# Folded attention values made in the first stream's bank between two of its iterations, and every engine's order set anew

### What does this kernel compute?

```python
# x, ctx: 4 batches of 256 tokens, D = 128
# layer 0, attention part (slots = layernorm(x))
Pn = rmsnorm(P, input_norm_w); k_proj = Pn @ Wk.T; v_proj = Pn @ Wv.T
for _ in range(3):
    q_proj = rmsnorm(slots, slot_norm_w) @ Wq.T
    attn = softmax(q_proj @ k_proj.T * SCALE, axis=-2)
    attn = attn / (attn.sum(-1, keepdims=True) + EPS)
    slots = gru_cell(attn @ v_proj, slots, wih, whh, bih, bhh)
x = x + tanh(g_xattn[0]) * slots
x = x + tanh(g_ffn[0]) * top2_of_8_experts(layernorm(x))            # one 128x128 matrix each
# layer 1, attention part: one head of 64, tiled 16 times in front of Wo
v = ctx @ Wv + bv
attn = softmax((layernorm(x) @ Wq + bq) @ (ctx @ Wk + bk).T / sqrt(64))
x = x + tanh(g_xattn[1]) * (tile(attn @ v, 16) @ Wo + bo)
x = x + tanh(g_ffn[1]) * top2_of_8_gelu_experts(layernorm(x))      # 128 -> 512 -> 128 each
```

### What does the change do?

The two products of folded_values go to SC(0) in place of GB(0), once stream 0's candidate input of iteration 2 has been read; the third hidden product of stream 0, which writes SC(0), waits until the bias row has been read. GpSimd scales bo by the gate (scale_bias), and VectorE makes the out bias in one step instead of two. All four engines' written-out orders are new; many steps move by a few places, above all those of the first 100 us.

```diff
+            def scale_bias():
+                pool.wait_ge(ld_bc, 32)
+                pool.wait_ge(tg_ready, 1)
+                pool.tensor_scalar(bias_row[:, :], bo_bc[:, :], tg[:, 1:2], None, ALU.mult).then_inc(bo_scaled, 1)
...
             def folded_values():
                 act.wait_ge(wvo_ps, 1)
-                act.activation(wvo[:, :], GB(0)[:, 0:D], ACT.Copy).then_inc(wvo_ready, 1)
+                act.activation(wvo[:, :], SC(0)[:, 0:D], ACT.Copy).then_inc(wvo_ready, 1)
...
             def out_bias_():
                 dve.wait_ge(wvo_ready, 1)
-                dve.wait_ge(ld_bc, 32)
-                link(dve.tensor_tensor(bias_row[:, :], GB(0)[:, D:2 * D], bo_bc[:, :], ALU.add))
-                dve.tensor_scalar(out_bias[:, :], bias_row[:, :], tg[:, 1:2], None, ALU.mult).then_inc(ob_ready, 1)
+                dve.wait_ge(bo_scaled, 1)
+                dve.scalar_tensor_tensor(out_bias[:, :], SC(0)[:, D:2 * D], tg[:, 1:2], bias_row[:, :],
+                                         ALU.mult, ALU.add).then_inc(ob_ready, 1)
...
# TensorE, hidden(s, i)
+                if s == 0 and i == 3:
+                    pe.wait_ge(ob_ready, 1)
                 slots_there(s, i)
...
# TensorE, folded_values()
-                pe.wait_ge(dve_done[0], DVE_AT["m1"])
-                pe.matmul(GB(0)[:, 0:D], wT1[:, 0, :], wo1[:, 0, :], start=True, stop=True)
-                pe.matmul(GB(0)[:, D:2 * D], vec[0:DH, R_BV:R_BV + 1].to_broadcast([DH, P]), wo1[:, 0, :],
+
+                pe.wait_ge(dve_done[0], DVE_AT["cand_in", 2])
+                pe.matmul(SC(0)[:, 0:D], wT1[:, 0, :], wo1[:, 0, :], start=True, stop=True)
+                pe.matmul(SC(0)[:, D:2 * D], vec[0:DH, R_BV:R_BV + 1].to_broadcast([DH, P]), wo1[:, 0, :],
                           start=True, stop=True).then_inc(wvo_ps, 1)
...
# TensorE's order around the folded values
-            state_gates(2, 2); slot_tokens(0); update_columns(1, 3); updates(2, 2); folded_values()
-            update_gates(1, 3); attn_keys(0); candidate(1, 3); attn_values(0); norm_columns(0, 1)
...
+            update_gates(1, 2); candidate(1, 2); update_columns(3, 1); update_gates(2, 1); folded_values()
+            candidate(2, 1); update_gates(3, 1); candidate(3, 1); hidden(1, 3); mean_squares(1, 3); hidden(0, 3)
...
# GpSimd's order
-            center_tokens(0); first_slot_rstd(1); split_up(0); split_down(0); slot_rstd(0, 2); split_up(1); we0_high()
-            slot_rstd(1, 2); we0_low(); fold_wo(); split_down(1); center_tokens(2); split_up(2); slot_rstd(0, 3)
...
+            center_tokens(2); center_tokens(1); first_slot_rstd(1); split_up(0); split_down(0); context_rstd(1)
+            gate_low(); scale_bias(); slot_rstd(0, 2); slot_rstd(1, 2); split_up(1); half_gate(); fold_wo()
...
# TensorE's order at the start of the large experts
-            candidate(3, 3); up(0); router(0); up(1); slot_tokens(2); up(2); attn_keys(2); slot_tokens(3); down(0)
...
+            update_columns(3, 3); norm_columns(0, 3); update_gates(3, 3); norm_columns(1, 3); slot_tokens(2)
+            candidate(3, 3); attn_keys(2); up(0); attn_values(2); up(1); router(0); norm_columns(2, 1); up(2); down(0)
```

More of the change, by code:

```diff
@@ L232, in flamingo_gated_two_layer_kernel @@
         wos_step, we0_high_ready, we0_ready = sem("wos_step"), sem("we0_high_ready"), sem("we0_ready")
-        wvo_ps, wvo_ready, ob_ready = sem("wvo_ps"), sem("wvo_ready"), sem("ob_ready")
+        wvo_ps, wvo_ready, ob_ready, bo_scaled = (sem(n) for n in ("wvo_ps", "wvo_ready", "ob_ready", "bo_scaled"))
         up_high, up_split, down_high, down_split = (sem(n) for n in ("up_high", "up_split", "down_high", "down_split"))
@@ L542, in _ @@
[L542 to L546, removed]
@@ new lines, in _ @@
+            gate_low(); scale_bias(); slot_rstd(0, 2); slot_rstd(1, 2); split_up(1); half_gate(); fold_wo()
+            split_down(1); split_up(2); split_down(2); slot_rstd(1, 3); split_up(3); slot_rstd(0, 3); slot_rstd(2, 2)
+            split_down(3); split_up(4); slot_rstd(3, 2); we0_high(); split_down(4); we0_low(); split_up(5)
+            split_down(5); norm_rstd(0, 1); split_up(6); route_scale(0); route_weights(0); route_gates(0)
+            norm_rstd(1, 1); slot_rstd(2, 3); route_scale(1); route_weights(1); route_gates(1); sum_experts(0, 0)
@@ new lines, in _ @@
+            sum_experts(0, 1); sum_experts(1, 0); sum_experts(1, 1); norm_rstd(0, 2); slot_rstd(3, 3); norm_rstd(1, 2)
+            norm_rstd(0, 3); norm_rstd(1, 3); norm_rstd(3, 1); norm_rstd(2, 1); route_scale(2); route_weights(2)
+            route_gates(2); split_down(6); sum_experts(2, 0); route_scale(3); route_weights(3); route_gates(3)
+            add_output(1); sum_experts(2, 1); sum_experts(3, 0); sum_experts(3, 1); norm_rstd(2, 2); norm_rstd(3, 2)
+            add_output(2); add_output(3); split_up(7); split_down(7); add_output(4); norm_rstd(2, 3); norm_rstd(3, 3)
@@ L552, in _ @@
+            add_output(5); add_output(6)
         @block.scalar
@@ L766, in _ @@
-            update_gate(2, 3); candidate(2, 3); update_gate(3, 3); candidate(3, 3)
-            for n in range(0, 4):
+            context_columns(0); context_squares(0); slot_keys(0); input_weights(); state_weights(); first_slots(1)
+            value_gates(); first_slots(0); hidden(1, 1); hidden(0, 1); vectors(); rstd_rows(1, 1); rstd_rows(0, 1)
+            context_columns(1); exps(1, 1); exps(0, 1); attn_weights(); slot_values(0, 1); slot_values(1, 1)
+            slot_keys(1); first_slots(2); context_squares(1); attn_key_weights(); update_columns(0, 1); hidden(2, 1)
@@ new lines, in _ @@
+            update_columns(1, 1); rstd_rows(2, 1); first_slots(3); gates(); reset_gate(0, 1); reset_gate(1, 1)
+            update_gate(0, 1); candidate(0, 1); gate_high(); hidden(3, 1); update_gate(1, 1); candidate(1, 1)
+            rstd_rows(3, 1); squares(0, 2); squares(1, 2); hidden(0, 2); hidden(1, 2); exps(2, 1); rstd_rows(0, 2)
+            exps(3, 1); rstd_rows(1, 2); slot_values(2, 1); exps(0, 2); slot_values(0, 2); exps(1, 2)
+            slot_values(1, 2); update_columns(0, 2); slot_values(3, 1); update_columns(2, 1); reset_gate(0, 2)
@@ new lines, in _ @@
+            update_columns(1, 2); update_gate(0, 2); reset_gate(1, 2); update_columns(3, 1); update_gate(1, 2)
+            candidate(1, 2); reset_gate(2, 1); candidate(0, 2); folded_values(); squares(1, 3); reset_gate(3, 1)
+            update_gate(2, 1); squares(0, 3); hidden(1, 3); candidate(2, 1); rstd_rows(1, 3); hidden(0, 3)
+            update_gate(3, 1); candidate(3, 1); squares(2, 2); exps(1, 3); rstd_rows(0, 3); slot_values(1, 3)
+            hidden(2, 2); rstd_rows(2, 2); exps(0, 3); squares(3, 2); slot_values(0, 3); update_columns(1, 3)
@@ new lines, in _ @@
+            exps(2, 2); hidden(3, 2); reset_gate(1, 3); slot_values(2, 2); rstd_rows(3, 2); update_columns(0, 3)
+            exps(3, 2); update_gate(1, 3); reset_gate(0, 3); update_columns(2, 2); candidate(1, 3); update_gate(0, 3)
+            candidate(0, 3); reset_gate(2, 2); update_gate(2, 2); slot_values(3, 2); candidate(2, 2); attn_keys(0)
+            norm_high(0, 1); squares(2, 3); route_tanh(0); attn_keys(1); update_columns(3, 2); norm_high(1, 1)
+            reset_gate(3, 2); scale_experts(0, 0); route_tanh(1); hidden(2, 3); update_gate(3, 2); candidate(3, 2)
@@ new lines, in _ @@
+            scale_experts(0, 1); scale_experts(1, 0); rstd_rows(2, 3); squares(3, 3); scale_experts(1, 1); exps(2, 3)
+            slot_values(2, 3); hidden(3, 3); normalise(0, 2); query_columns(0); rstd_rows(3, 3); update_columns(2, 3)
+            normalise(1, 2); attn_exps(0); query_columns(1); reset_gate(2, 3); weight_columns(0); exps(3, 3)
+            attn_exps(1); slot_values(3, 3); update_gate(2, 3); weight_columns(1); load_gelu(); candidate(2, 3)
+            update_columns(3, 3); normalise(0, 3); norm_high(0, 3); normalise(1, 3); reset_gate(3, 3); norm_high(1, 3)
@@ L768, in _ @@
+            attn_keys(2); update_gate(3, 3); candidate(3, 3)
+            for n in range(0, 3):
                 gelu(n)
-            attn_keys(2); router_tanh(0); gelu(4); attn_keys(3); norm_high(2, 1); gelu(5); gelu(6); norm_high(3, 1)
-            route_tanh(2); gelu(7); gelu(8); route_tanh(3); scale_experts(2, 0); gelu(9); scale_experts(3, 0)
-            gelu(10); scale_experts(2, 1); gelu(11); gelu(12); scale_experts(3, 1)
+            router_tanh(0); attn_keys(3); norm_high(2, 1); gelu(3); gelu(4); norm_high(3, 1); gelu(5); gelu(6)
@@ L772, in _ @@
+            route_tanh(2); gelu(7); scale_experts(2, 0); gelu(8); route_tanh(3); gelu(9); gelu(10)
+            scale_experts(2, 1); scale_experts(3, 0); gelu(11); gelu(12); scale_experts(3, 1)
             for n in range(13, 16):
                 gelu(n)
[L774 to L777, removed]
@@ L778, in _ @@
-            normalise(3, 3); gelu(27); normalise(2, 3); norm_high(3, 3); gelu(28); norm_high(2, 3)
```

(115 more changed lines are left out.)

108 lines of the change are left out of this document (10 added, 98 removed).

### What did one profiled run look like?

The page is one execution under the profiler, slowest core; times in us unless marked ns, Lnnn a source line. Parts: engine busy times, 40 slices in busy tenths (PEclk is TensorE's granted clock), DMA queues, the critical chain, the costliest instruction groups (busy, mean ns, idle before and its releaser), DMA issues.

```text
span 212.9 us, 3686 instructions
## 1 busy us (share of the span) xinstructions
PE 202.1 (95%) x1095; PEld 167.1 (78%) x1095; DVE 165.8 (78%) x544; ACT 168.0 (79%) x406; POOL 94.0 (44%) x140
## 2 busy tenths in 40 slices
PE   7899999999999988988999999969999999999993
PEld 6577888998999857866788888758778888888882
DVE  2638875988899999689698998837887868776874
ACT  3398796987974778879668899898988888999990
POOL 4655699999996874110024944881230300000000
PEclk9999999999999999999999999999999999999999
DMA  4797320032241000000005300300000323410001
GB/s 128 200 181 211 98 75 1 11 93 99 59 143 49 2 0 3 2 0 3 0 16 184 102 3 0 99 0 0 3 0 0 116 84 80 122 45 5 0 3 49
DMA packets 15353, 12.07 MB, mean 57 GB/s; under 512 B 1694, under 2 KB 12246, under 8 KB 15334
## 3 DMA queue, kind: packets, MB, share of 16 engines
q1 hardware_dynamic: 15334, 11.84, 19.5%
HBM read 11.28 MB, written 0.56 MB: 56 GB/s over the span
## 4 chain that ended last, share of the span: by engine, by line
PE 80%; DVE 9%; ACT 6%; issue 3%; ACTq 0%; POOL 0%; DVEq 0%; POOLq 0%
PE PS L1493 18%; PE PS L1198 9%; PE PS L1200 8%; PE PS L1199 8%; PE PS L1193 6%; PE PS L1324 5%; PE PS L1299 4%; PE PS L1284 2%; PE PS L1316 2%; PE PS L1317 2%; PE PS L1436 2%; PE PS L1334 2%; PE PS L1336 1%; PE PS L1335 1%; PE PS L1310 1%
## 5 line engine op out<-in xcount | busy, mean ns | idle before, releaser
L1069 DVE TENSOR_TENSOR hl<-c_tok,hh 128x512 fp32r<-128x512 f32 x63 | 44.8, 713 | 16.4 <-ACT c_tok L730 15.6
L727 ACT ACTIVATE hh<-PS,vec 128x512 fp32r<-128x512 f32 x63 | 43.6, 692 | 10.5 <-PE PS L1200 6.3
L730 ACT ACTIVATE c_tok<-PS,vec 128x512 f32<-128x512 f32 x63 | 43.3, 688 | 0.0
L1198 PE MATMUL PS<-xh,w1h 128*128 128x512 f32 x64 | 26.1, 407 | 2.5 <-ACT c_tok L730 1.8
L496 POOL TENSOR_TENSOR rs<-ve,neg_half 128x2 f32<-128x2 f32 x12 | 10.3, 860 | 36.4 <-DVE ve L945 36.2
L1200 PE MATMUL PS<-xh,w1l 128*128 128x512 f32 x64 | 25.2, 393 | 0.0
L1199 PE MATMUL PS<-xl,w1h 128*128 128x512 f32 x64 | 25.2, 393 | 0.0
L1493 PE MATMUL PS<-hh,w2h 128*128 128x512 f32 x60 | 24.6, 410 | 0.0
L1493 PE MATMUL PS<-hh,w2l 128*128 128x512 f32 x60 | 23.9, 398 | 0.0
L1493 PE MATMUL PS<-hl,w2h 128*128 128x512 f32 x60 | 23.7, 394 | 0.0
L1198 PEld LDWEIGHTS PS<-xh,w1h 128*128 128x128 f32 x64 | 12.0, 188 | 5.4 <-ACT c_tok L730 2.0
(11 more groups left out here) (260 smaller groups left out, 551.1 us busy)
## 6 DMA issues: line engine op xcount, KB each, us to landing
wbc<-gates_dram SPq DMA_DIRECT2D x16, 256.0 KB, 3.4
w1r<-in_L_ffn_W SPq DMA_DIRECT2D x8, 256.0 KB, 2.7
w2r<-in_L_ffn_W SPq DMA_DIRECT2D x8, 256.0 KB, 2.9
x_tok<-in_x SPq DMA_DIRECT2D x2, 256.0 KB, 3.3
c_tok<-in_ctx SPq DMA_DIRECT2D x2, 256.0 KB, 3.7
late<-in_L_xattn_Wo SPq DMA_DIRECT2D x1, 512.0 KB, 6.1
wbc<-in_L_ffn_We SPq DMA_DIRECT2D x1, 512.0 KB, 6.2
out_x<-pn_tok SPq DMA_DIRECT2D x1, 256.0 KB, 3.5
```

The costliest lines, as they stand in the source:

```text
L727: act.activation(hh[n % NH][:, :], up_bank(n), ACT.Gelu, bias=b)
L730: act.activation(hx[n % 2], up_bank(n), ACT.Gelu, bias=b).then_inc(gelu_ready, 1)
L1069: dve.tensor_tensor(hl[n % NH][:, :], hx[n % 2], hh[n % NH][:, :].bitcast(f32), ALU.subtract).then_inc(hl_ready, 1)
L1198: pe.matmul(bank, xhi, whi, start=True, stop=False)
```

### How long did it take before?

| | us |
|---|---|
| time, median of 3 runs | 214.77 (212.86 to 214.81) |
| the profiled execution's own time | 214.7 |
| its span | 212.9 |
| TensorE (PE) busy | 202.1 |
| ScalarE (ACT) busy | 168.0 |
| VectorE (DVE) busy | 165.8 |
| GpSimd (POOL) busy | 94.0 |

### What was expected?

Limits: four streams' handoffs around TensorE to about 60 us, VectorE from 60 to 80 us, TensorE and ScalarE together after about 97 us. Sum: 214.8 - 0.9 + 0.3 - 0.7 = 213.5 us, range 210.5 to 216.8 us.

### What happened to the run time?

The edit cost 1.9% of the run time.

| | before | after |
|---|---|---|
| time, median | 214.70 us (212.86 to 214.81, 4 runs) | 218.17 us (215.96 to 220.32, 4 runs) |
| ratio | 1 | 1.0186, 95% interval 1.0129 to 1.0243 |
| span of the traced execution | 212.9 us | 214.1 us |
| TensorE / ScalarE / VectorE / GpSimd busy | 202.1 / 168.0 / 165.8 / 94.0 | 201.9 / 169.6 / 167.3 / 96.3 |

The kernel became slower. The four executions after had spans of 214.1, 215.7, 216.8 and 218.4 us with mean granted TensorE clocks of 1.000, 0.992, 0.984 and 0.984. The traced one is the shortest, with the clock up throughout, so its trace lacks part of the slowdown. The ratios in this text leave out executions over 1.5% longer than the fastest of the same kernel, such as the longest one here (220.32 us), and so need not equal the ratio of the medians.

A forecast was written before the change was run, and what follows sets the result against it.

The forecast's parts named there:

- the gain of 0.7 us forecast for the new orders: TensorE from 70 to 80 us, busy 9.07 us of 10: the new orders were to close 0.7 us of the gap.
- The fold leaves VectorE's and TensorE's full stretch and saves 0.9 us: Busy stretch: 0.6 us off VectorE and 0.63 us off TensorE's chain, partly overlapping, so 0.9 us saved.
- Stream 0's wait for the bias costs 0.3 us: TensorE's third iteration of stream 0 waits until values and bias are copied out; 0.3 us given back.
- Wo is folded in time: GpSimd's folding of Wo, 5.06 us ending at 39.2 us before, was expected in time despite earlier work standing behind it.
- The new orders let streams 2 and 3 finish sooner before the large experts: Ahead of the feed-forward stage, streams 2 and 3 were to finish sooner; no separate size given.
- The way to the other side: Streams 0 and 1 wait together, feed-forward starts 2.5 us later: 217 us; chance of slower by over 1% 0.18.
- The base of 214.8 us: Time of the whole kernel before the change, from which the forecast's terms were added and subtracted.

### Why was the prediction wrong?

The forecast was 213.5 us in a range of 210.5 to 216.8 us, with a chance of 0.18 for slower by over 1%. The median was 218.17 us against 214.70 us.

The step that failed is the gain of 0.7 us forecast for the new orders: they cost 2.5 to 3.3 us with TensorE's clock up, and more where it fell.

**The main cause is the new orders, not the moved fold** (the two products that make the folded attention values and their bias row). With the folded values moved and the orders of before, the kernel took 213.63 us against 213.15 us (ratio 1.0015, interval 0.9975 to 1.0056). With the new orders and the move it took 217.89 us against 213.03 us on the same chip. These 4.86 us between the medians fall into two parts:

- **About 2 us are TensorE's clock.** The new orders leave TensorE waiting 1.5 us at 81 us and 1.7 us at 94 us, where it was busy 2.12 and 2.32 us of 4 us. In some executions the granted clock then fell from 2.4 to 1.2 GHz, and four products that take 1.10 us took 2.04 us. With 24 unused products put into the two waits, the clock stayed at 0.997 or more in every execution and the median fell by 2.28 us, from 217.89 to 215.61 us. The changed kernel's own eight executions say the same: 215.96 and 216.37 us at a mean clock of 1.000, 217.41 and 217.63 us at 0.992, 218.38 and 218.71 us at 0.984. The last two, 219.95 and 220.32 us, are at 0.984 as well; their further 1.6 us fit a longer start, as the kernel before has in some executions, but neither was traced.
- **2.5 to 3.3 us are the order itself.** This much is left over the kernel before with the waits filled (215.61 against 213.15 us) and in the two executions at a mean clock of 1.000 (215.96 and 216.37 us). With the waits filled the large experts start 3.0 us later (97.9 instead of 94.9 us) and need 0.5 us less from there (115.8 instead of 116.3 us). That stage is not to blame: with the old orders back in it, behind the new front and with the waits filled, the kernel took 216.65 us, not less.

Why the new front is longer is seen in the traces, and was not isolated by a run. The old orders let stream 0 lead: its last slots were ready at 56.2 us and stream 1's at 63.6 us, so the small experts of stream 0 filled VectorE while stream 1 iterated. In the new orders both were ready at 63.4 and 64.0 us; VectorE was busy 6.67 us from 50 to 60 us instead of 8.99 us, with a wait of 1.24 us for ScalarE where its longest had been 0.40 us, and then had the work of both streams at once. TensorE's two long waits come in stretches in which VectorE is busy 3.86 and 3.52 us of 4 us. An exchange of the two streams in iteration 3 left both together, ready at 63.5 and 64.8 us, and took 219.75 us; so it is not the rank of stream 0 behind stream 1 that costs. That their coming together costs is the explanation that fits, but it is argued: no run kept stream 0 early with the other new orders, and which engine's order does the harm was not tested.

The steps of the prediction in turn:

- *The fold leaves VectorE's and TensorE's full stretch and saves 0.9 us.* The steps moved as said (0.34 us of VectorE at 44.8 us instead of 0.59 us at 61 us), but the saving was mis-sized: the move alone gave 213.63 against 213.15 us, no gain. Both kernels have a shorter and a longer group of executions, apart by what happens in the first 10 us, and in either group the kernel with the move was about 0.5 us longer (213.31 to 213.70 against 212.79 to 213.32 us, 215.16 to 215.44 against 214.63 to 214.90 us). The likely reason is that the same products now stand earlier on a TensorE that is just as full there (9.96 us of the 10 us from 40 us before the change).
- *Stream 0's wait for the bias costs 0.3 us.* The wait is that of TensorE's third hidden product, which must let the bias be read first. In the new orders no such wait showed. In the old orders, with the bias step placed late, it was 1.50 us and the kernel took 215.93 us.
- *Wo is folded in time.* Right: the folding ended at 37.9 us, the products ran at 42.2 us.
- *The new orders close 0.7 us of gaps.* This step failed, and it decided the result. Gaps of 0.93 us in one window were read as slack to be won; the new orders closed that one (70 to 80 us: 10.00 us busy) and opened larger ones: 1.11 us from 60 to 70 us, and the waits of 1.5 and 1.7 us from 80 us on. That an order is new says nothing of its sign.
- *The new orders let streams 2 and 3 finish sooner before the large experts.* This was wrong too: stream 2's third slots start at 96.5 us instead of 96.4 us, and stream 3's only at 102.5 us, where the shorter execution of before had both made by 97.1 us.
- *The way to the other side: pairing streams 0 and 1 makes both wait together and the large experts start 2.5 us later, 217 us.* The pairing and the slip (3.0 to 3.5 us with the clock up) came out; the wait for the bias had no part in it. It was given too small a chance, and the fall of the clock, which makes a gap cost more than its length, was missing. The slip was added to a base of 214.8 us that was itself 1.7 us too high, so that 217 us comes near 218.17 us partly by luck.
- *The base of 214.8 us.* Three of the first four executions of before were of its longer group, in which two products near 9 us took 1.92 instead of 1.02 us. Later runs put the median near 213.1 us.

The fold and the new orders are not independent. With the new orders and the fold in its old place behind stream 0's slots, the kernel took 219.29 to 223.52 us. Compared at the same mean clock of 0.992, the move is worth 1.7 to 1.9 us within the new orders (219.29 against 217.63 and 217.41 us, with one execution on that side), and nothing within the old. The medians lie 5.4 us apart (223.25 against 217.89 us), but that holds further falls of the clock, and a longer start in the one that was traced. That paired streams cannot cover the fold in its old place is the likely reason, not a tested one.

### What carries over to other kernels?

When streams share engines with different limits, try to keep them apart in phase: in this kernel the stream that was ahead fed the engine that the others left idle. Judge a new order by when the last input of the next stage is ready and by the longest single waits of TensorE, not by one gap in a busy share. Where a wait like the one of 1.45 us can't be removed and executions of the kernel spread at different mean clocks, unused products in the wait are a quick test of whether the clock is what costs. Where executions fall into groups by their start, compare group with group: that showed 0.5 us of cost that the ratio, with its interval of 0.9975 to 1.0056, left open.

### What did the runs show of the hardware that was not expected?

- Single waits of 1.45 us (with one of 0.57 us behind it) and of 1.67 us, inside a stretch in which TensorE was otherwise busy, were enough for the granted clock to fall to 1.2 GHz in some executions of one kernel and not in others: the changed kernel's eight executions had mean clocks of 1.000 (two), 0.992 (two) and 0.984 (four). A traced execution at 1.000 has the same waits (1.46 and 0.56 us, and 1.67 us). A wait of 1.50 us at 42 us, in the old orders with the fold moved and the bias step late, was not followed by a fall in the execution traced (granted 1.00 from 42 to 50 us).
- The two groups of the kernel before, 1.7 to 1.9 us apart at mean clocks mostly of 0.998 in both, differ in the first 10 us: the same two products took 1.02 us in the shorter and 1.92 us in the longer execution. The granted clock in the windows reads 1.00 there in both, so at the start of a trace the durations of products have to be read instead.
